# A copy of the attention sums from PSUM to SBUF ahead of the division

### Which function is being tuned?

```python
q = (xn @ Wq).reshape(b, n, HEADS, DIM_HEAD).transpose(0, 2, 1, 3) * scale
kv = cn @ Wkv
k, v = (kv[..., :DIM_HEAD], kv[..., DIM_HEAD:])
sim = jnp.einsum('bhid,bjd->bhij', q, k)
attn = jax.nn.softmax(sim, axis=-1)
out = jnp.einsum('bhij,bjd->bhid', attn, v)
out = out.transpose(0, 2, 1, 3).reshape(b, n, INNER) @ Wo
...
x = x + jnp.tanh(g_xattn[0]) * _L0_xattn_ref(_layernorm(x, axis=-1), ctx_1024, ...)
x = x + jnp.tanh(g_ffn[0]) * _L0_ffn_ref(_layernorm(x, axis=-1), ...)
```

### Which lines change?

ScalarE copies O, with the denominators, into a new SBUF tile O_raw at the end of each round, behind the exponentials of the step after it. The division waits for that copy and reads O_raw. The next round's first `weigh`, and the first two expert outputs, wait for the copy and no longer for the division.

```diff
--- before.py
+++ after.py
@@ -218,6 +218,7 @@
         mxT = sb("mxT", [P, 32])
         rden = sb("rden", [P, 2, 4])
         O_sb = sb("O_sb", [P, 2, TT, GH * DH])
+        O_raw = sb("O_raw", [P, 2, 4 * (DH + 1)])
         OT = sb("OT", [P, H // 2, N])
 
         w1_hi = sb("w1_hi", [P, E, FF], F32R)
@@ -283,8 +284,8 @@
 
         job_mm = sem("job_mm")
         bank_free = [sem(f"bank_free_{i}") for i in range(JRING)]
-        scores_done, exp_done, lo_dve, lo_rest, pv_done, o_evac = (
-            sem(n) for n in ("scores_done", "exp_done", "lo_dve", "lo_rest", "pv_done", "o_evac"))
+        scores_done, exp_done, lo_dve, lo_rest, pv_done, o_raw, o_evac = (
+            sem(n) for n in ("scores_done", "exp_done", "lo_dve", "lo_rest", "pv_done", "o_raw", "o_evac"))
 
         rw_split, w_hi_done, pick_made, pick_ready, w_split = (
             sem(n) for n in ("rw_split", "w_hi_done", "pick_made", "pick_ready", "w_split"))
@@ -568,6 +569,13 @@
                         nc.scalar.activation(P32[0:kp, s % 2, CH:GC], half_bank(s, 1)[0:kp, :], ACT.Exp,
                                              scale=SCALE).then_inc(exp_done, 1)
 
+                def take_sums(r):
+
+                    act.wait_ge(pv_done, (r + 1) * KT)
+                    if r:
+                        act.wait_ge(o_evac, 2 * r)
+                    nc.scalar.activation(O_raw[:, :, :], O[:, :, 0:4 * (DH + 1)], ACT.Identity).then_inc(o_raw, 1)
+
                 def gelus(q, half):
                     if half == 0:
                         act.wait_ge(h_mm, 2 * q + 1)
@@ -608,6 +616,8 @@
                             evacuate(job, n)
                         if half == 0 and (s - SPLIT_AT) % 2 and SPLIT_AT <= s < SPLIT_AT + 2 * E:
                             round_expert(s - SPLIT_AT)
+                    if s < NS and s % KT == KT - 1:
+                        take_sums(s // KT)
 
                 def evacuate_late(*job):
                     evacuate(job, AT[job][1])
@@ -996,8 +1006,8 @@
 
                 def divide(r):
 
-                    dve.wait_ge(pv_done, (r + 1) * KT)
-                    heads = O[:, :, 0:4 * (DH + 1)].rearrange("p u (i c) -> p u i c", c=DH + 1)
+                    dve.wait_ge(o_raw, r + 1)
+                    heads = O_raw[:, :, :].rearrange("p u (i c) -> p u i c", c=DH + 1)
                     dve.reciprocal(rden[:, :, :], heads[:, :, :, DH])
                     dve.drain()
                     if r == 0:
@@ -1332,7 +1342,7 @@
                     b, kp = r // G, keys_of(kt)
                     if kt == 0:
                         if r:
-                            pe.wait_ge(o_evac, 2 * (r - 1) + half + 1)
+                            pe.wait_ge(o_raw, r)
                         else:
                             pe.wait_ge(v_lo, 2)
                         if half == 0 and r == G:
@@ -1381,7 +1391,7 @@
                     if q >= 2:
                         pe.wait_ge(y_used, q - 1)
                     else:
-                        pe.wait_ge(o_evac, 2 * R)
+                        pe.wait_ge(o_raw, R)
                     for k in range(NB):
                         half, cols = k // 2, slice(k % 2 * N, (k % 2 + 1) * N)
                         if k == 0:
```

### What does the profiler show before the change?

How to read it: one execution, slowest core, us unless ns; L and a number is a source line. 1 busy time by engine, 2 the same in 40 slices (tenths; PEclk the granted TensorE clock), 3 DMA queues, 4 the chain that set the end, 5 groups by cost and what they waited for, 6 DMA issues and landing times.

```text
span 404.1 us, 9619 instructions; the slowest of 8 cores (397.3 to 404.1 us)
## 1 busy us (share of the span) xinstructions
PE 357.9 (89%) x3794; PEld 285.8 (71%) x3794; DVE 325.7 (81%) x693; ACT 298.2 (74%) x579; POOL 164.1 (41%) x130
## 2 busy tenths in 40 slices
PE   0489899988999999899999989999887879989995
PEld 0345577766877778688788868778655658979894
DVE  2879898899769887986897798798889888686675
ACT  1482577666787798678988879889968889767782
POOL 6006454376677545455576445565643000000000
PEclk9988788888888888889999999999999999999998
DMA  6451095100010003000100100000000000000000
GB/s 167 130 105 70 7 258 154 28 3 0 2 28 2 2 2 70 0 2 2 28 2 2 29 2 2 19 11 2 2 3 2 2 0 4 1 2 0 14 3 13
DMA packets 6504, 11.86 MB, mean 29 GB/s; under 512 B 1338, under 2 KB 4156, under 8 KB 6460
## 3 DMA queue, kind: packets, MB, share of 16 engines
q1 hardware_dynamic: 4556, 6.72, 6.6%
q0 software_dynamic: 1056, 4.19, 3.8%
q10 hardware_dynamic: 848, 0.33, 0.4%
HBM read 8.00 MB, written 0.26 MB: 20 GB/s over the span
## 4 chain that ended last, share of the span: by engine, by line
PE 58%; DVE 21%; ACT 8%; DVEq 4%; issue 4%; DMA 2%; POOLq 2%; POOL 1%; ACTq 0%
PE PS L1327 9%; PE PS L1239 8%; PE PS L1328 8%; PE PS L1394 5%; DVE PL L978 4%; PE PS L1351 4%; DVE cm L933 4%; PE PS L1376 4%; PE PS L1355 4%; PE PS L1353 4%; DMA x_sb<-x_dram 2%; PE PS L1191 2%; DVE w_lo L919 2%; PE PS L1137 2%; PE PS L1271 2%
## 5 line engine op out<-in xcount | busy, mean ns | idle before, releaser
L718 POOL TENSOR_TENSOR PL<-P,PH 128x640 f16<-128x640 f32 (+1 forms) x91 | 133.6, 1469 | 109.4 <-ACT P L568 107.8
L933 DVE TENSOR_REDUCE cm<-PS 128x1 f32<-128x400 f32 x224 | 118.6, 566 | 22.2 <-PE PS L1239 21.4
L1327 PE MATMUL PS<-QH,K 128*128 128x512 f32 (+1 forms) x208 | 101.0, 485 | 3.6 <-ACT P L568 1.9
L1351 PE MATMUL PS<-VH,PH 128*128 128x65 f16 (+1 forms) x832 | 92.9, 199 | 8.0 <-DVE PL L984 4.8
L1351 PEld LDWEIGHTS PS<-VH,PH 128*128 128x128 f16 (+1 forms) x832 | 78.0, 100 | 30.4 <-issue 14.3
L1353 PE MATMUL PS<-VL,PH 128*128 128x64 f16 (+1 forms) x832 | 91.7, 196 | 0.0
L1355 PE MATMUL PS<-VH,PL 128*128 128x65 f16 (+1 forms) x832 | 91.5, 197 | 0.0
L978 DVE TENSOR_TENSOR PL<-P,PH 128x384 f16<-128x384 f32 (+2 forms) x104 | 76.1, 732 | 12.6 <-ACT P L560 11.9
L1328 PE MATMUL PS<-QL,K 128*128 128x512 f32 (+1 forms) x208 | 85.9, 413 | 0.0
L1239 PE MATMUL PS<-K,QH 128*128 128x400 f32 x224 | 72.2, 378 | 9.4 <-DVE cm L933 8.7
L1353 PEld LDWEIGHTS PS<-VL,PH 128*128 128x128 f16 (+1 forms) x832 | 80.0, 101 | 0.0
(11 more groups left out here) (183 smaller groups left out, 523.3 us busy)
## 6 DMA issues: line engine op xcount, KB each, us to landing
w_raw<-w_dram POOLq DMA_DIRECT2D x2, 2048.0 KB, 16.5
QH<-QH SPq DMA_DIRECT2D x8, 256.0 KB, 2.9
K<-K SPq DMA_DIRECT2D x2, 416.0 KB, 3.9
ctx_sb<-ctx_dram SPq DMA_DIRECT2D x2, 384.0 KB, 6.6
ctx_sb<-ctx_dram SPq DMA_DIRECT2D x1, 768.0 KB, 5.4
wq_sb<-Wq_dram SPq DMA_DIRECT2D x1, 512.0 KB, 9.0
w_raw<-Wff_dram SPq DMA_DIRECT2D x1, 512.0 KB, 8.7
wo_sb<-Wo_dram SPq DMA_DIRECT2D x1, 512.0 KB, 10.2
```

Source lines behind the costliest of these rows:

```text
L718: nc.gpsimd.tensor_tensor(PL[0:kp, s % PRING, LOWD:GC], P32[0:kp, s % 2, LOWD:GC], PH[0:kp, s % PRING, LOWD:GC], ALU.subtract).then_inc(lo ...
L933: dve.tensor_reduce(cm[:, m // MC, m % MC:m % MC + 1], bank[:, 0:MCHUNKS[m % MC][1]], AX.X, ALU.max).then_inc(free, 1)
L1327: pe.matmul(bank, K1[b][:, ks], QH[:, c0:c0 + CH], start=True, stop=False)
L1351: pe.matmul(O[:, half, o0:o0 + DH + 1], hi, VH[0:kp, b, kt, :], start=(kt == 0 and k == 0), stop=False, skip_group_check=True)
```

### How fast was the old version?

| | before |
|---|---|
| time, median of 3 runs (lowest to highest) | 402.82 us (402.33 to 404.29) |
| profiled execution, its own time | 405.85 us |
| span of its slowest core, first to last instruction | 404.1 us |
| TensorE matmul busy | 357.9 us (89%) |
| VectorE busy | 325.7 us (81%) |
| ScalarE busy | 298.2 us (74%) |
| GpSimd busy | 164.1 us (41%) |

### What happened to the run time?

Slower: a run takes 0.85% more time than it did.

The kernel takes 405.78 us (median of 6 runs, 405.15 to 406.86) against 403.38 us for the kernel before (median of 6 runs, 402.33 to 424.59): a ratio of 1.0085, 95% interval 1.0058 to 1.0111. By that ratio, which doesn't count the run of 424.59 us, it is about 3.4 us more; the two medians as they stand differ by 2.4 us.

The account below looks back on a forecast made before the run. The prediction took TensorE to pace the attention rounds, with ScalarE close behind. It summed 3.5 us for late exponentials plus 0.5 behind the last round minus 1.6 saved to +2.4 us, about 405.2 us, range 402.0 to 409.0.

Parts of the forecast that it names:

- ScalarE held before the next exponentials: At seven of eight round ends, exponentials start 1.0 to 1.3 us late; 0.5 us of each reaches TensorE, 3.5 us.
- One of its two readings: At one round end, next exponential 205.64 us, V matmuls' end about 206.49; with the copy it starts near 207.0, 1.3 late.
- TensorE released by the copy: Before the next round overwrites the sums, TensorE's wait for the division goes: 1.6 us saved over all rounds.
- VectorE held before the division: Last round: copy queues on ScalarE, division starts late, about 0.5 us more; elsewhere VectorE waits for the copy, unpriced.
- The other side of the forecast: ScalarE's idle gaps absorb every delay, only the 1.6 us wait goes: 401.2 us; faster by over 0.5% had chance 0.12.

### Why the prediction came near, and which of its steps failed

The kernel became 0.85% slower (0.58% to 1.11%), about 3.4 us; forecast were 2.4 us, to 405.2 us, and 405.78 us were measured. The direction and the range held. That the sum came near is luck: an oversized cost stood against a gain that didn't come, and two costs were not counted.

The cause of the slowdown is that the copy puts a third engine between the last V matmul and the division, and so makes each of three in-order queues (ScalarE's, VectorE's and TensorE's) wait in a new place. Measured from the end of one attention round to the end of the next (rounds 0 to 7), and on to the core's end, the program grew by 4.4 us in the sum of the medians (the interval of the ratio stands for 2.3 to 4.5 us), and the runs account for 3.9 us of it:

- **ScalarE held before the next exponentials, 1.4 us.** The prediction said that they would start 1.0 to 1.3 us late at seven round ends, and that 0.5 us of each delay reaches TensorE, 3.5 us in all. They start 0.75 to 1.72 us late, 1.27 us in the middle case, counted from the end of the round's last V matmul. (One of its two readings took 206.49 us, where the next score matmul starts, for the end of the V matmuls, which was at 206.66 us; there the delay was 1.56 us and not 1.3.) The term that was mis-sized is the share that reaches TensorE: with ScalarE's wait and a copy of weights put alone into the kernel before, rounds 3, 5 and 6 grew by 0.35 to 0.40 us, round 1 by 0.50 us, rounds 4 and 7 by 0.1 us or less, round 2 became 0.2 us shorter, and the time grew by 0.13% (-0.06% to 0.33%). The slack behind a round's end takes up more than was guessed, and not the same everywhere: 1.60 us late cost 0.09 us in round 4, 1.15 us late cost 0.35 us in round 5. ScalarE's wait alone, 0.6 us late at the end of round 4, lengthened round 1 by 0.44 us, round 2 by 0.13 us and no other round; a copy of weights alone lengthened nothing that shows.
- **TensorE released by the copy, 1.5 us.** This is the step that failed. The prediction counted 1.6 us saved, because TensorE's waits for the division, 1.6 us in the list of waits, would go. They went from the list, and next to nothing came of it: with that wait put back into the changed kernel, rounds 2, 3, 4 and 7 and the part behind the last round stayed within 0.06 us, and only round 5 became longer, by 0.24 us on cores that differ by twice that. The 1.6 us was hardly idle time of the matmuls. The list counts TensorE's weight loads with its matmuls, and on the core that it was read from, core 4, all six waits are those of weight loads, which overlap matmuls still in flight; the V matmul behind such a load stands without idle time:

```profile
207.51 0.53 PE L1239 MATMUL PS<-K,QH 128*128 128x400 f32 x2
...
208.00 0.10 PEld L1351 LDWEIGHTS PS<-VH,PH 128*128 128x128 f16 x1 [0.31 <-DVE O_sb L1006]
208.01 0.20 PE L1351 MATMUL PS<-VH,PH 128*128 128x65 f16 x1
```

At the ends of rounds 1 to 6 that load idles 0.17 to 0.34 us in the kernel before (core 2), and still 0.17 to 0.26 us in the changed kernel, with no wait to blame:

```profile
240.36 0.10 PEld L1361 LDWEIGHTS PS<-VH,PH 128*128 128x128 f16 x1 [0.18 <-issue]
```

Only at the start of round 1 did the matmuls wait for the division in the kernel before, 0.65 us on five of the other cores, and there the release did harm. VectorE, which finds the column maxima of the next round's scores, is the one that is behind in round 1; TensorE ran ahead and then stood idle for 1.8 to 2.1 us in one piece, where with the wait it stands 0.65 and 1.08 us in two. Behind the long idle time its granted clock fell on 5 of 8 cores, for some microseconds, to half (1.2 GHz in place of 2.4), and round 1 took 38.0 to 38.2 us there. On the three cores whose clock held, with the same idle time, it took 36.5 to 36.7 us, and with the wait put back 36.5 us: the price is the clock, and the idle time doesn't bring its fall every time. Over all the kernels run, the clock fell behind that place on 19 of the 24 cores of the three with the early release (on all 8 where TensorE idled over 3 us, on 11 of 16 where it idled 1.8 to 2.1 us), and on none of the 32 cores of the five without it that ran at the full clock till there. That the idle time brings the fall down is inferred from this; what else differs in that place, the order in which TensorE does its work, was not varied by itself. The Trainium skill, "TensorE: Matmul & The Clock Gate", section "What's actually happening", has a clock gate set by how busy the array has been; the trace agrees as far as it goes, on core 0 with 1.00 ahead of the idle time and 0.79 over the 8 us behind its start.
- **VectorE held before the division, 1.0 us.** Behind the last round the prediction gave 0.5 us for the division that starts late; it was 0.6 us, with VectorE idle 1.27 us for a copy that stood in line on ScalarE though the sums were long done. For the rounds it said that VectorE would wait for the copy, but put no price on it: in round 7, where VectorE does all the low halves itself, the division started 0.3 us later behind the round's end (0.68 us in place of 0.39 on core 0), and that came out as 0.3 us. With the division not waiting for the copy, both went to zero (34.86 us and 60.72 us, against 34.86 and 60.81 before), 0.3 and 0.7 us under the changed kernel. The Trainium skill, "PSUM — Partial Sum Buffer", section "Engine vs sequencer instructions", calls the queues of ScalarE and VectorE strictly first in, first out; the trace agrees: on core 2 ScalarE had written the inputs of the low half that stands behind the division by 344.38 us, and it started at 345.87 us, as the division came to its end.

The rest, some 0.4 us, lies mostly in round 6, where stretches of lower clock come and go on some cores of several kernels; it stays open. So does the order of the first two by size: the timed ratios, 1.0045 (1.0003 to 1.0087) with the release undone and 1.0085 (1.0058 to 1.0111) with it, overlap, and only the stretches tell them apart.

The other side of the forecast, all delays absorbed and 1.6 us gained, was wrong above all in its gain: of ScalarE's delays, some 9 us over the seven round ends, all but 1.4 us were in fact absorbed.

A later place for the copy was no cure. Behind two more activations, ScalarE's wait shrank to 0.16 us at the first round's end, yet the kernel took 1.89% more (1.71% to 2.07%) than before: the later the copy, the later the division, and everything behind it in VectorE's queue. Half of it, 3.8 of 7.7 us, lies in round 1, where all 8 cores lost clock.

### What carries over to other kernels?

A wait in the list is worth something only if the matmuls stood idle in it, and not just a weight load that overlaps others, and if nothing else holds the engine a little later: look at the rows of the wait, and at what the released work meets next, before counting it as a gain. Putting a copy on a less busy engine between producer and consumer costs its place in two queues, the copier's and the consumer's; price the delay against the slack behind it at each place, since here 1.15 us late cost 0.35 us behind one round's end and 1.60 us late cost 0.09 us behind another. And where another engine is the slow one, releasing TensorE early can do no more than gather its idle time into one piece, as in round 1 here, where 0.65 and 1.08 us became 1.8 us or more.

### What did the hardware show that was not expected?

A division that reads SBUF can take far longer than one that reads PSUM. In the kernel before, each of the 128 multiplications of the division on the 8 cores took 0.41 to 0.43 us; from SBUF the median is 0.425 us, but the longest takes 1.62 us. Round 1's end on core 0 of the changed kernel (VectorE, both multiplications in one row; GpSimd):

```profile
131.60 1.97 DVE L1016 TENSOR_TENSOR O_sb<-O_raw,rden 128x256 f32<-128x256 f32 x2
131.88 2.95 POOL L728 TENSOR_TENSOR PL<-P,PH 128x640 f16<-128x640 f32 x2 [0.17 <-ACT PH L554]
```

and of the kernel before:

```profile
132.51 0.76 DVE L1006 TENSOR_TENSOR O_sb<-PS,rden 128x256 f32<-128x256 f32 x2
```

The Trainium skill, "SBUF — State Buffer", section "Who interferes with whom", says that a VectorE instruction with two SBUF inputs contends with a GpSimd instruction that reads SBUF, and calls the pair of ports that the two share an exclusive lock. The trace agrees: GpSimd's first subtraction ran from 131.88 to 133.28 us, and the second multiplication, which started at 131.94 us, ended only at 133.56 us, 1.2 us late. In the changed kernel this cost nothing that shows (round 2, 38.59 us against 38.64 us); with the copy two activations later it met the division at the end of round 0, and lengthened it from 0.76 to 1.98 us.
